# Attention head and expert counts: a key product, two kinds of copies and a bias product moved in the order of a transformer block's first slots, and a count moved ahead of two opening steps

**Trace summary.** The page is one execution under the profiler, slowest core; times in us unless marked ns, Lnnn a source line. Parts: engine busy times, 40 slices in busy tenths (PEclk is TensorE's granted clock), DMA queues, the critical chain, the costliest instruction groups (busy, mean ns, idle before and its releaser), DMA issues.

```text
span 556.2 us, 13370 instructions
## 1 busy us (share of the span) xinstructions
PE 521.5 (94%) x4133; PEld 476.5 (86%) x4133; DVE 369.8 (66%) x949; ACT 279.5 (50%) x564; POOL 244.9 (44%) x346
## 2 busy tenths in 40 slices
PE   4599999999999999898899999999999999999991
PEld 3488999998998898897798898999999999999981
DVE  5646657676676779698765789544445666777762
ACT  3345455654555544465453555555555555555540
POOL 5165434567668746465531452000004454665342
PEclk9889999999999999899898999999999999999997
DMA  7201313333432363144441556532224666777643
GB/s 232 83 1 59 95 39 97 124 115 98 141 114 79 104 190 96 67 163 147 157 151 59 177 176 216 169 120 77 77 77 125 183 200 198 219 225 234 183 132 120
DMA packets 63874, 73.93 MB, mean 133 GB/s; under 512 B 8128, under 2 KB 56512, under 8 KB 63808
## 3 DMA queue, kind: packets, MB, share of 16 engines
q1 hardware_dynamic: 56560, 55.45, 31.5%
q0 software_dynamic: 6272, 16.79, 10.2%
q10 hardware_dynamic: 976, 0.84, 0.5%
HBM read 42.78 MB, written 32.37 MB: 135 GB/s over the span
## 4 chain that ended last, share of the span: by engine, by line
PE 82%; DVE 7%; issue 6%; ACT 2%; DMA 1%; POOL 1%; POOLq 0%; SPq 0%; ACTq 0%; DVEq 0%
PE pair L947 42%; PE pair L1151 11%; PE pair L1033 8%; PE pair L984 5%; PE pair L1168 3%; PE pair L996 3%; PE pair L1153 2%; PE pair L1211 2%; PE pair L1064 1%; PE pair L1054 1%; PE pair L1045 1%; PE pair L1106 1%; PE pair L1220 1%; DVE top L1394 1%; DMA ys<-y_scratch,list_at 1%
## 5 line engine op out<-in xcount | busy, mean ns | idle before, releaser
L718 POOL DMA_INDIRECT ys<-y_scratch,list_at x64 | 64.7, 1012 | 137.6 <-ACT hThi L808 91.8
L703 POOL DMA_INDIRECT xe_scratch<-stage,list_at x64 | 65.2, 1019 | 46.8 <-ACT hrelu L824 9.4
L947 PE MATMUL pair<-w2hi,hThi 128*128 x284 | 79.9, 281 | 1.3 <-ACT y_sb L801 0.9
L947 PE MATMUL pair<-w2lo,hThi 128*128 x284 | 80.2, 283 | 0.0
L947 PE MATMUL pair<-w2hi,hTlo 128*128 x284 | 79.4, 280 | 0.0
L1337 DVE TENSOR_TENSOR hTlo<-pair,hThi 128x512 fp32r<-128x512 f32 x71 | 49.0, 690 | 43.2 <-ACT hThi L808 33.0
L1151 PE MATMUL pair<-long,probT 128*128 128x136 f32 x512 | 73.0, 285 | 1.9 <-ACT probT L887 1.9
L1353 DVE TENSOR_TENSOR hsq<-pair,hrelu 128x512 f32<-128x512 f32 x71 | 48.9, 689 | 35.7 <-ACT hrelu L824 33.4
L1151 PEld LDWEIGHTS pair<-long,probT 128*128 128x128 f32 x512 | 63.9, 190 | 5.8 <-ACT probT L887 4.8
L824 ACT ACTIVATE hrelu<-pair 128x512 f32<-128x512 f32 x71 | 42.5, 599 | 51.3 <-PE pair L947 44.4
L947 PE MATMUL pair<-w1hi,xgThi 128*128 x142 | 62.6, 441 | 0.0
(11 more groups left out here) (184 smaller groups left out, 1285.0 us busy)
## 6 DMA issues: line engine op xcount, KB each, us to landing
xg<-xe_scratch SPq DMA_DIRECT2D x71, 128.0 KB
y_scratch<-y_sb SPq DMA_DIRECT2D x71, 128.0 KB
raw<-in_L_ffn_W SPq DMA_DIRECT2D x16, 512.0 KB
xs<-in_x SPq DMA_DIRECT2D x16, 256.0 KB, 3.1
x_scratch<-xs SPq DMA_DIRECT2D x16, 256.0 KB, 2.2
xn_scratch<-xn SPq DMA_DIRECT2D x16, 256.0 KB
stage<-xn_scratch SPq DMA_DIRECT2D x32, 128.0 KB
x1s<-x_scratch SPq DMA_DIRECT2D x32, 128.0 KB
```

The source lines that it names most:

```text
L703: pool.indirect_dma_start(xe_dram[:, :], bass.IndirectOffsetOnAxis(ap=list_at[:, k, t:t + 1], axis=0), stage[i][:, :], None).then_inc(d_xe ...
L718: pool.indirect_dma_start(ys[t % YB][:, k, :].bitcast(I32), None, y_dram[:, :], bass.IndirectOffsetOnAxis(ap=list_at[:, k, t:t + 1], axis= ...
L947: mm = pe.matmul(dst, l(k), r(k), start=(k == 0 and i == 0), stop=(k == n - 1 and i == 2))
```

**Timings so far.**

| | us |
|---|---|
| median of 3 runs | 554.75 |
| lowest, highest | 554.02, 557.82 |
| the profiled execution | 558.11 |
| its span in the trace | 556.2 |
| PE busy in the span | 521.5 (94%) |
| DVE, ACT, POOL busy | 369.8, 279.5, 244.9 |

**Computes.**

```python
# x: (4, 1024, 256); ctx: (4, 77, 256); 16 heads of 16; 8 experts, top 2, hidden 512
x = x + tanh(g_xattn) * attention(layernorm(x), ctx, ctx)      # Wq, Wk, Wv, Wo with biases
x = x + tanh(g_ffn) * ffn(layernorm(x))
# ffn: the router's softmax picks two of eight experts for a row; each is
#   relu(x @ W1[e]) ** 2 @ W2[e]; the two are summed with the router's weights
```

**Modification.** In the head (slots -7 to 1):
- the second key product is issued behind the first transposition of rows and not right behind the first key product; its `kT` is made by ACT behind the first `khi`
- DVE makes the first low half of the rows ahead of the first `klo`, the low half of the second group of rows behind the second maximum, and the second `klo` and the ones in slot -1, behind the short value copies
- the two value products of batch 0 stand in slots -4 and -1 (before: -5 and -3), their copies in slots -2 and -1
- the bias product is issued behind the first long scores and a maximum product, and not ahead of them

In the routing, `count` stands ahead of `open0` and `opened0` in the five groups with halves.

```diff
         def value_step(s):
             for b in range(B):
-                at_slots = [-5, -3] if b == 0 else [UB * b - 9, UB * b - 5]
+                at_slots = [-4, -1] if b == 0 else [UB * b - 9, UB * b - 5]
...
             if lag == 3:
-                return [None, None, "place"] + ["mid", "open0", "opened0"] * halves + ["count"]
+                return [None, None, "place"] + ["mid"] * halves + ["count"] + ["open0", "opened0"] * halves
...
-                    for c in range(DC):
-                        act.wait_ge(t_k, c + 1)
-                        act.activation(kT[:, c, :], bank[2 + c][:, 0:B * KEYS], ACT.Identity,
-                                       bias=bk_sb[:, c:c + 1]).then_inc(a_kT, 1)
-                    act.wait_ge(d_bq, 16 * DC)
+                    act.wait_ge(t_k, 1)
+                    act.activation(kT[:, 0, :], bank[2][:, 0:B * KEYS], ACT.Identity,
+                                   bias=bk_sb[:, 0:1]).then_inc(a_kT, 1)
...
+                if s == EARLY + 1:
+                    act.wait_ge(t_k, 2)
+                    act.activation(kT[:, 1, :], bank[3][:, 0:B * KEYS], ACT.Identity,
+                                   bias=bk_sb[:, 1:2]).then_inc(a_kT, 1)
+                    act.wait_ge(d_bq, 16 * DC)
...
-            for c in range(DC):
-                key_product(c)
+            key_product(0)
             pe.wait_ge(d_const, 16)
...
-                if s == BIAS:
-                    take_shared()
-                    pe.wait_ge(v_bvw, 1)
...
+                if s == EARLY + 1:
+                    key_product(1)
                 vs = score_half(s)
...
                 if nv is not None and s <= 0:
                     value_product(nv)
+                if s == BIAS:
+                    take_shared()
+                    pe.wait_ge(v_bvw, 1)
...
-                g = xnT_group(s)
-                if g is not None:
...
+                g_rows = xnT_group(s)
+                if g_rows is not None and g_rows != 1:
+                    rows_low(g_rows)
+                if s == EARLY + 1:
+                    key_low(0)
...
                 if u1 is not None and u1 % GT == 1:
                     max_step(u1)
+                if g_rows == 1:
+                    rows_low(1)
...
-                if nv is not None and s <= 0:
-                    value_copies(nv)
+                if s in (-2, -1):
+                    value_copies(s + 2)
...
+                if s == -1:
+                    key_low(1)
+                    value_ones()
```

More of the change, by code:

```diff
@@ L445, in key_step @@
         def key_step(s):
-            for b in range(B):
+            for b in range(1, B):
                 for c in range(DC):
-                    if s == (c - 6 if b == 0 else UB * b - 12 + 4 * c):
+                    if s == UB * b - 12 + 4 * c:
                         return b, c
         def key_split(s):
[L452 to L456, removed]
+            return (0, s + 5) if s + 5 in range(DC) else key_step(s - 1)
         def weight_piece(s):
@@ L466, in shared_steps @@
         def shared_steps(s):
-            steps = (("xn2T", xn2T_group(s)), ("xnT", xnT_group(s)), ("value", value_step(s)), ("top", top_half(s)),
+            steps = (("xn2T", xn2T_group(s)), ("xnT", xnT_group(s)), ("value", value_step(s) if s > 0 else None),
+                     ("top", top_half(s)),
                      ("q", q_group(s)), ("count", count_group(s)), ("block", table_at(s, 5)),
-                     ("bias", 0 if s == BIAS else None),
+                     ("value", value_step(s) if s <= 0 else None), ("bias", 0 if s == BIAS else None),
                      ("logit", logit_group(s)), ("attnT", attnT_group(s)), ("wo", wo_group(s)))
@@ L1165, in _ @@
                     value_product(nv)
+                if s == BIAS:
+                    take_shared()
+                    pe.wait_ge(v_bvw, 1)
+                    pe.wait_ge(d_wo, 32)
+                    for d in range(DC):
+                        mm = pe.matmul(shared_place["bias", 0][:, 0:D], bv_wide[:, d, :], wo_sb[:, d, :],
+                                       start=(d == 0), stop=(d == DC - 1))
+                    mm.then_inc(t_bo, 1)
                 if vs is not None:
@@ L1355, in ffn, with value_ones, key_low, rows_low @@
                     sum_rows(sum_at[j])
+            def value_ones():
+                dve.wait_ge(v_init, 3)
+                for i in range(2):
+                    for n0, n1, part in long_parts(v_long[i]):
+                        for c in range(2):
+                            dve.tensor_copy(part[:, c, :, :].rearrange("p n (w e) -> p n w e", e=VW)[:, :, :, DH],
+                                            C("long").unsqueeze(1).broadcast_to([P, n1 - n0, 2]))
+                    ins = dve.tensor_copy(v_short[i][:, :, :].rearrange("p c (h e) -> p c h e", e=VW)[:, :, :, DH],
+                                          C("short").unsqueeze(1).broadcast_to([P, 2, UH]))
+                ins.then_inc(v_ones, 1)
+            def key_low(c):
+                dve.wait_ge(a_khi, c + 1)
+                dve.tensor_tensor(klo[0][:, c, :], kblock[:, :], khi[0][:, c, :].bitcast(F32), ALU.subtract).then_inc(v_klo, 1)
+            def rows_low(g):
+                dve.wait_ge(a_xnT, g + 1)
+                dve.tensor_tensor(xnTlo[:, :, :].rearrange("p c n -> p (c n)"), shared_place["xnT", g],
+                                  xnThi[:, :, :].rearrange("p c n -> p (c n)").bitcast(F32),
+                                  ALU.subtract).then_inc(v_xnT, 1)
             for s in SLOTS:
@@ L1359, in _ @@
                     ffn(ffn_at(s))
[L1360 to L1369, removed]
                 if s == TABLES:
@@ L1528, in _ @@
                     dve.tensor_scalar(bo_sb[:, :], bo_sb[:, :], tg[:, 0:1], None, ALU.mult).then_inc(v_bo, 1)
-                step = key_step(s)
-                if step and step[0] == 0:
-                    c = step[1]
+                if s in (EARLY, EARLY + 1):
+                    c = s - EARLY
                     if c == 0:
                         dve.wait_ge(d_const, 16)
+                        dve.wait_ge(v_init, 1)
                     dve.wait_ge(a_kT, c + 1)
                     dve.wait_ge(v_klo, c)
-                    if c == 0:
-                        dve.wait_ge(v_init, 1)
                     for out_, k, own_ in key_block(0, c):
@@ L1540, in _ @@
                     ins.then_inc(v_kblock, 1)
-                    dve.wait_ge(a_khi, c + 1)
-                    dve.tensor_tensor(klo[0][:, c, :], kblock[:, :], khi[0][:, c, :].bitcast(F32), ALU.subtract).then_inc(v_klo, 1)
+                if s == -1:
+                    key_low(1)
+                    value_ones()
                 while plan:
```

**Predicted.** PE was taken to bound the kernel, busy 499.3 of 509 us. Profiled 558.11 less 2.75 (waits), 3.0 (clock), 2.8 (head) gave 549.6, 548.1 with all stretches gone; between that and 549.8 the forecast was 549.0 us, range 546.0 to 552.5.

**After the run.** Faster: a run takes 1.3% less time than it did.

| | before | changed |
|---|---|---|
| median of 4 runs each (before: the three above and 555.26) | 555.0 us (554.02 to 557.82) | 548.3 us (547.84 to 549.46) |
| ratio, 95% interval | | 0.9874 [0.9835, 0.9913] |
| profiled execution | 558.11 us, span 556.2 | 548.08 us, span 546.3 |

What follows compares the result with a forecast made beforehand.

Steps and rivals of the forecast that it cites:

- The counts: Routing groups with halves: PE's three long waits for count shrink by 1.02, 0.93 and 0.80 us, 2.75 in all.
- The clock at the counts: Behind the three long count waits: two of three low clock stretches go, 1.5 us each, 3.0 us; ends 0 and 4.5.
- Case B: At the counts: waits go but the clock gives nothing, median falls by 2.75 + 1.5 to 550.5 us; chance 0.27.
- The sign of being wrong: In the changed kernel's profile: low clock stretches at the counts without long waits would make the forecast wrong.
- The head: Before the first weighted values: earlier products and scores bring these from 31.89 to between 28.9 and 30.4 us.
- The gain of the first maxima: Head: third maximum product 1.5 us early, given back as the second query product waits for short value copies, until 21.6.
- The forecast of 2.8 us: Head in the profiled execution: weighted values begin 2.8 us earlier, mainly from moving the bias behind the first scores.
- The ends of 0.5 and 3.5: Head: lower and upper ends, in us, of the gain taken as 2.8 us for the profiled execution.
- The sum of 549.8: Whole kernel: lowest run of before, 554.02, less 2.75 for waits and 1.5 for the head, no clock gain.
- C: At the next exponentials: PE waits there instead, two thirds of the gain lost, 553 us left; chance 0.13.
- D: Head: lower clock sets in earlier and holds through the scores, three more 1.5 us stretches, slower at 556.7 us; chance 0.05.
- Its condition: Head: the lower-clock rival was to be decided by the second query product beginning after 23 us.

Runs made afterwards that it cites:

- e2: The changed kernel with count back behind the opening steps, so the head's moves alone: 555.95 us against 557.55 for before, ratio 0.9958.
- e3: The kernel before with only the bias product moved behind the first long scores: one profiled execution, 555.87 us, no timed runs.
- e4: The kernel before with all head moves except the bias product's, and the old place of count: one profiled execution, 555.61 us, no timed runs.
- e7: The changed kernel with two unused 128x256 DVE additions ahead of count in the first four groups: 566.66 us against 556.62 for before, ratio 1.0181.
- e8: The changed kernel with five 128x8 DVE copies ahead of count in the first four groups: 568.04 us against 556.64 for before, ratio 1.0208.
- e1: The kernel before with only count moved ahead of the two opening steps: 551.03 us against 557.55, ratio 0.9894.
- e9: The kernel before with only count moved ahead of the opening steps, on another chip: 552.1 us against 556.64, ratio 0.9923.
- e6: The changed kernel with batch 0's short value product and copies in slot 0, behind the second query product: 548.47 us against 556.62 for before, ratio 0.9833.
- e5: The changed kernel again, unaltered, on another chip: 550.51 us against 556.62 for before, ratio 0.9878.
- e10: The changed kernel again, unaltered, on e9's chip: 548.78 us against 556.64 for before, ratio 0.9873.
- e11: The changed kernel with batch 0's short value product in slot 1, behind the first long scores: 549.8 us against 556.64 for before, ratio 0.9888.

**Why the prediction was right, point by point.**

**The counts: right.** 1.02 + 0.93 + 0.80 = 2.75 us were forecast, 1.01 + 0.92 + 0.80 = 2.73 measured. The opening steps behind `count` cost PE nothing that shows. POOL waits longer for them, once 1.87 and once 0.89 us against once 1.64 before, at its indirect transfers near 312 us, and PE's waits don't grow by it.

**The clock at the counts: right in kind, both sizes off.** Forecast were two of three stretches at 1.5 us, 3.0 in all. All three went, at 1.23, 1.22 and at most 1.85 us: 4.3. That there were three to lose was the luck of that execution of before: with the same waits, e2 had three, e3 two and e4 one. The prediction took the lower level as standing behind each long wait; in four executions it came with 8 of 12. The ratio of 1.81 for twelve query products was applied to a whole stretch, but part of a stretch runs at other work and at waits on DVE, which the clock doesn't speed up; e7 and e8 put it at 1.2 to 1.3 us. Case B, waits without clock, has fallen: e1 gained 6.5 us where the waits are 2.73 (e9, the same kernel, 4.5, whose interval of 2.7 to 5.8 just reaches them), e2 has low stretches back with the waits, and e7 and e8 made them where there had been none. The sign of being wrong, low stretches at the counts without long waits, was not seen in the changed kernel; once, in e7, it was, behind 0.43 us. The Trainium skill's rule on idle gaps ("TensorE: Matmul & The Clock Gate", section "HAM oscillation — how this bites in real kernels") stood behind B; the traces here disagree with it, since a count wait of 0.80 us was followed by the lower level, in e3 too.

**The head.** The first query product was forecast at 11.8 and began at 11.74; the third maximum product 18.9, measured 18.21; the second query product 21.6, measured 21.49; the scores 25.3, measured 25.08; the weighted values 28.9 at the full clock, measured 28.94. That the second query product came out to 0.1 us is luck in part. The second group's `xn` began at 15.02 and not at 15.6, so the short value product could start at 19.25 and not at 20.0, and then it took 1.73 us at the lower clock and not 1.03. The gain of the first maxima was given back where the prediction said, and e4 shows it alone. That this wait on the copies is the cause, e6 shows; that it also hides a second one, on the shared bank, the prediction did not see, nor did the expectation of e6. The forecast of 2.8 us for the profiled execution compares with 2.95. That rested on scores at the full clock, which this execution had and e5's did not (weighted values at 30.63). The ends of 0.5 and 3.5 hold for the other chips: 1.6 us in e2, 3.3 between e9 and e10.

**The median.** 549.0 was forecast, 548.3 measured. The sum of 549.8, worked out from the lowest run of before, supposed that this run had nothing left to gain from the clock. The lowest run of the changed kernel is 547.84, 6.2 us below it where 4.25 were summed, so that is likely where the 0.7 us lie; but the clock of that run of before is not on record, and with four runs each 0.7 us is within the scatter.

**The rivals left.** C, the gain lost at the next exponentials: not seen, PE's waits for them are 1.8 us in all against 1.9 before. D, a lower clock from the head's thin work through the scores: an earlier and longer lower level was there in e5 (18.9 to 29.1), e10 (18.4 to 25.2, short of the scores) and e11 (18.3 to 31.9), and the weighted values came 0.8 to 2.5 us later (30.63, 29.69 and 31.41 against 28.94), e11 being another kernel; all three stayed faster than before. Its condition, the second query product after 23 us, was never met, and in e5 the clock stayed down through the scores all the same; the condition was wrong.

**What to carry to other kernels.**

Where an engine has small steps for two readers, the one that the busiest engine waits for goes first, and its wait is priced with what the granted clock did behind it: here 2.7 us of waits brought up to 4.3 us more in the profiled pair, and the count's move as a whole 6.5 and 4.5 us in the medians of two chips. One profile doesn't price it, since the same waits came with one to three low stretches. An early start of one step is worth only what the next shared resource lets through: before moving a product, follow the bank and the copies up to the next long row of matmuls. A head of thin work is judged by medians on one chip, since its clock differs from one execution to the next.

**What the runs showed of the hardware.**

**Small steps on DVE took up to twelve times as long beside POOL.** The added 128x8 copies took 171 to 2104 ns with the same operands and shape, the 128x256 additions 424 to 2356 ns. The slow ones looked at lie where POOL had additions of its own and indirect transfers; in e7, DVE and POOL:

```profile
129.45 2.81 DVE L1298 TENSOR_TENSOR ahead<-cst 128x256 f32<-128x256 f32 x2
130.25 1.27 POOL L769 TENSOR_TENSOR xs<-xs,bo_sb 128x512 f32<-128x512 f32 x1
```

The Trainium skill ("GPSIMD Engine Reference", section "1. Specifications") says that the two engines share their SBUF interfaces and contend at DVE instructions with two SBUF inputs or in a two-port mode; the additions, up to 2356 ns, agree with it. The copies have one input, and whether they ran in such a mode no row shows. A run that takes POOL's work away was not made, so the cause is argued.

**The time of a run goes with its mean granted clock.** Among the 17 runs of before beside e1, those at 0.984 took 555.3 and 555.5 us and the one at 0.975 took 559.3; a line through all 17 falls by 4.1 us for 0.01. Most of the spread of one and the same program goes with the clock; which of the two sets the other, this doesn't show.
